# LoRA conditioning and a top-2 mixture of experts on one core: operands laid out by the host, packed W, and a new order of x and closing products

## The chip, the cores and the metric

The kernel runs on 1 core of one Trainium2 chip. Times are device microseconds of that core; a kernel's time is the median of its runs. Profile figures are of one profiled execution.

## The reference

For each of 8 batches of 256 tokens with 1024 columns, x goes through an adapter of rank 16 chosen by an id, the result h through a gate and all 8 experts, of which the two best gate values count, softmaxed; the sum is added to x. All is float32.

```python
Bx = einsum('bni,bri->bnr', x, B[ids])          # x (8,256,1024), B (8,16,1024)
h = einsum('bnr,bor->bno', Bx, A[ids])          # A (8,1024,16)
gate_logits = einsum('bsh,he->bse', h, gate_w)  # gate_w (1024,8)
top_vals, top_idx = top_k(gate_logits, 2)
w_e = scatter(softmax(top_vals), top_idx)       # zero for the other six
out = einsum('bseo,bse->bso', einsum('bsh,eho->bseo', h, expert_w), w_e)
return x + out                                  # expert_w (8,1024,1024)
```

## The kernel before

Since h has rank 16, the kernel never forms it. It computes M[a, e] = A[a]^T W[e] for all adapters and experts (128 rows: 8 adapters by 16 ranks; per step one expert and one block of 512 output columns), and Bx and the gate values of each batch. G, 128 columns per token, is Bx times each expert's weight; a closing product of G (turned) with the M of the batch's adapter gives the output of one batch and block, which VectorE adds to x.

**Steps.** There are 16 steps: block 0 with experts 0 to 7, block 1 with experts 0 to 7. A step is 8 matmuls of 128x512 (`experts_product`, line 579, each shown as two passes) into one of four PSUM banks. W comes in halves of 1 MB over SP's queue into four slots; a load waits until the slot was used (`W_used`). A pair of steps is copied from PSUM into `M_sb` in pieces of 32 or 16 partitions: `whole` (line 182) and `first_half` (line 187), the odd adapters by ScalarE, the even ones by VectorE, four copies each per step. A step of even number waits for the copies of the pair two before it.

**x.** In block 0 a batch of x (1 MB, tokens on the partitions) arrives between the W loads. TensorE turns it in 16 transposes per batch (line 594), ScalarE and VectorE copy the result from PSUM to `xT`, and ScalarE keeps x in `x_keep` (line 357). Then comes `BxT_product` (line 608): 8 matmuls packed four side by side, with `BG_now`, the batch's adapter and gate columns, staged by GpSimd. One step later `Bx_transposes` (line 617), routing on VectorE (lines 472 to 505, with one exponential on ScalarE), and `g_transposes` (line 624). The order of a step of block 0 is: half of the x transposes, Bx transposes, 4 matmuls of the step, the other x transposes, 4 matmuls, G transposes, BxT product.

**Closing products** (`final`, line 658): two matmuls of 128x512 for each batch and block, 16 in all, with `GT_now` staged by ScalarE (line 366) and the adapter number read by TensorE from `ids_sb` (line 652). Those of block 0 begin after step 10: one each after steps 10 to 15, then batches 6 and 7, during which the last pair is copied, then the eight of block 1. VectorE adds (line 531); stores go out per batch and block, the last ones in tiles.

**Start.** A (0.5 MB) is turned by copies into `A_T` (two orders); gate times A and a transpose give AG (lines 675, 681); W's first half product waits for its data; between steps 0 and 1 come 16 small matmuls (lines 693, 694) that turn B and make BG, copied by ScalarE. SP's queue carries A, W of step 0, B, W of step 1, x 0 and so on in this order.

Of the kernel before, what the change touches and what calls it, by code (L numbers as in the profile page):

```python
# [4 lines left out]

P = 128
Q = 32
# [5 lines left out]
AX_X = mybir.AxisListType.X  # L35
TOP = 2
LANES8 = 8
DMA = 16
ROUTE_OPS = 15
GAP_OP = 5  # L40
AG_STEPS = 2
LAG = 2
BEGIN = 2
WARM_UP = 7
KEEP_WARM = 2


def adaln_ffn(nc, x, ids, A, B, gate_w, W, out):
    NB, S, D = x.shape
    NA, H, R = A.shape  # L50
    E, _, O = W.shape
    J = S // P
    C = D // P
    CG = C // 2
    K = H // P
    HALF = K // 2
    N = 512
    BLOCKS = O // N
# [5 lines left out]
    assert RG <= Q and C % QUADS == 0  # L64
    assert NA * R == P and E * R == P and 2 * R == Q and NB == E and E == LANES8 and J == 2 and BLOCKS == 2

    x_dram = x.rearrange("b (p j) i -> p b j i", j=J)
    out_dram = out.rearrange("b (p j) o -> p b j o", j=J)
    A_dram = A.rearrange("a (p k) r -> p a (k r)", k=K)
    W_dram = W.rearrange("e (p k) o -> p e k o", k=K)  # L70
    gate_dram = gate_w.rearrange("(p k) e -> p k e", k=K)

    with ExitStack() as ctx:
# [9 lines left out]

# [10 lines left out]
        A_sb = sb("A_sb", [P, NA, K * R])  # L94
        A_T = [sb(f"A_T{v}", [P, K, P]) for v in range(2)]
        B_sb = sb("B_sb", [P, D])
        gate_sb = sb("gate_sb", [P, K, E])
        gate_wide = sb("gate_wide", [P, K, Q])
        AG = sb("AG", [P, E])
        AG_T = sb("AG_T", [P, P])  # L100
        BG = sb("BG", [P, NA, C, Q])
        BG_now = [sb(f"BG_now{q}", [P, C, Q]) for q in range(2)]
        W_sb = [sb(f"W_sb{n}", [P, HALF, N]) for n in range(4)]
        M_sb = sb("M_sb", [P, BLOCKS * NA, N])

        x_in = [sb(f"x_in{q}", [P, J, D]) for q in range(2)]
        x_keep = sb("x_keep", [P, NB, J, D])
        xT = sb("xT", [P, C, J * P])
        BxT = sb("BxT", [P, J * P])
# [11 lines left out]
        GT = sb("GT", [P, NB, J * P])  # L121
        GT_now = [sb(f"GT_now{q}", [P, J, P]) for q in range(2)]

        ps_P = bank("ps_P", [P, BANKS, N])
        ps_X = [bank(f"ps_X{g}", [P, N]) for g in range(2)]
        ps_B = [bank(f"ps_B{q}", [P, N]) for q in range(2)]
        BX_AT = J * P
        ps_F = [ps_X, ps_B]
        BG_banks = (ps_P[:, 2, :], ps_P[:, 3, :], ps_B[1], ps_B[0])

        A_landed = sem("A_landed")
        B_landed = sem("B_landed")
        ids_landed = sem("ids_landed")
        gate_landed = sem("gate_landed")
        x_landed = [sem(f"x_landed{q}") for q in range(2)]
        W_landed = [sem(f"W_landed{n}") for n in range(4)]
        W_begun = sem("W_begun")
# [3 lines left out]
        A_turned = [sem(f"A_turned{half}") for half in range(2)]  # L141
        tables = sem("tables")
        gate_widened = sem("gate_widened")
        AG_T_done = sem("AG_T_done")
        AG_T_copied = sem("AG_T_copied")
# [3 lines left out]
        xT_done = sem("xT_done")  # L149
        xT_copied = [sem(f"xT_copied{g}") for g in range(2)]  # L150
# [3 lines left out]
        x_kept = sem("x_kept")  # L154
# [5 lines left out]
        GT_staged = sem("GT_staged")  # L160
        W_used = sem("W_used")
        slots_freed = sem("slots_freed")
# [8 lines left out]

# [11 lines left out]
        def store_tile(engine, b, j):  # L189

            columns = slice(N, 2 * N)
            engine.dma_start(out_dram[:, b, j, columns], x_keep[:, b, j, columns]).then_inc(stored[1], DMA)

        def store(engine, b, blk):
            columns = slice(blk * N, (blk + 1) * N)
            engine.dma_start(out_dram[:, bass.ds(b, 1), :, columns].rearrange("p b j n -> p (b j) n"),
                             x_keep[:, bass.ds(b, 1), :, columns].rearrange("p b j n -> p (b j) n")
                             ).then_inc(stored[blk], DMA)

        def turn_A(copy, half, version):  # L200
            chunks = slice(half * HALF, (half + 1) * HALF)
            if version == 0:
                copy(A_T[0][:, chunks, :].rearrange("p k (a r) -> p k a r", a=NA),
                     A_sb[:].rearrange("p a (k r) -> p k a r", k=K)[:, chunks]).then_inc(A_turned[half], 1)
            else:
                swapped = A_T[1][:].rearrange("p k (j h r) -> p k j h r", h=2, r=R)
                given = A_sb[:].rearrange("p (j h) (k r) -> p k j h r", h=2, k=K)
                for h in range(2):
                    copy(swapped[:, chunks, :, h, :], given[:, chunks, :, 1 - h, :]).then_inc(A_turned[half], 1)

        @block.sync
        def _(sp):
            def place(trip, q):

                step = trip * 2 + q
                return step & (E - 1), ((step >> (E.bit_length() - 1)) & (BLOCKS - 1)) * N

            def load_W(e, column, q, half):
                n = 2 * q + half
                sp.dma_start(W_sb[n][:],  # L220
                             W_dram[:, bass.ds(e, 1), half * HALF:(half + 1) * HALF, bass.ds(column, N)]
                             .rearrange("p e k o -> p (e k) o")).then_inc(W_landed[n], DMA)

            def load_x(b, q):
                sp.dma_start(x_in[q][:], x_dram[:, bass.ds(b, 1)].rearrange("p b j i -> p (b j) i")
                             ).then_inc(x_landed[q], DMA)
# [525 lines left out]
```

## Time and profile before

| | us |
|---|---|
| median of 3 runs | 183.94 (183.76 to 183.97) |
| span of the profiled execution (its own time is not given apart) | 182.4 |
| TensorE busy | 172.8 |
| VectorE busy | 96.0 |
| ScalarE busy | 81.6 |
| GpSimd busy | 5.5 |
| HBM read / written | 43.03 / 8.39 MB |

PE is TensorE, PEld its weight loads, DVE VectorE, ACT ScalarE, POOL GpSimd, SPq and ACTq the queues that issue DMAs. Busy time is the union of an engine's instructions, and passes of TensorE overlap in it; the chain that ended last counts each stretch of time once, from what released it.

### The profile page before, as it was taken

The page shows a single profiled execution, that of the slowest core. Times are in us where ns is not written, and L with a number is a line of the kernel's source. Part 1 is how long each engine was busy: PE and PEld are TensorE (multiplying, and loading weights), DVE is VectorE, ACT ScalarE, POOL GpSimd, SP SyncE. Part 2 cuts the span into 40 slices and gives each one's busy share as a digit, 9 for nine tenths or more (in the row PEclk, how much of TensorE's full clock was granted, in tenths as well). Part 3 has the DMA queues.
Part 4 walks back from the last instruction along what each step waited for, and adds up shares of the span by engine and source line. Part 5 has one row for each costly group of instructions (what it writes and reads, how often), then busy time and mean ns, then how long its engine had stood idle before and what let it go on. Part 6 is the DMA issues. An engine that isn't in the chain of part 4 may idle for free.

```text
span 182.4 us, 2457 instructions
## 1 busy us (share of the span) xinstructions
PE 172.8 (95%) x667; PEld 86.7 (48%) x668; DVE 96.0 (53%) x261; ACT 81.6 (45%) x145; POOL 5.5 (3%) x24
## 2 busy tenths in 40 slices
PE   6599999999999999999999999999999999989990
PEld 6337545555554555555554444444444444424430
DVE  0400035839294765939399287309432941496871
ACT  2303255739374665739374546009202932481200
POOL 4000100000000000000000000000000000000000
PEclk9999999999999999999999999999999999999999
DMA  4899998999888889879978789959998963037787
GB/s 118 309 396 406 408 383 293 350 343 337 338 285 285 314 298 337 339 260 338 304 247 238 226 239 274 328 151 264 380 347 244 273 263 115 0 117 283 296 327 242
DMA packets 23927, 51.50 MB, mean 282 GB/s; under 512 B 1264, under 2 KB 2288, under 8 KB 22896
## 3 DMA queue, kind: packets, MB, share of 16 engines
q1 hardware_dynamic: 22544, 49.29, 78.3%
q10 hardware_dynamic: 1376, 2.13, 3.2%
q8 instruction: 3, 0.05, 0.1%
q14 instruction: 4, 0.03, 0.0%
HBM read 43.03 MB, written 8.39 MB: 282 GB/s over the span
## 4 chain that ended last, share of the span: by engine, by line
PE 88%; DMA 5%; ACT 2%; SPq 1%; issue 0%; DVE 0%; DVEq 0%
PE ps_P L579 59%; PE ps_X L594 8%; PE ps_B L658 7%; PE ps_X L658 7%; DMA W_sb<-W_dram 5%; PE ps_B L608 4%; PE ps_B L624 1%; PE ps_B L617 1%; ACT M_sb L187 1%; ACT M_sb L182 1%; DVE x_keep L531 0%; PE ps_P L694 0%; PE ps_B L694 0%; SPq L247 0%; SPq L248 0%
## 5 line engine op out<-in xcount | busy, mean ns | idle before, releaser
L579 PE MATMUL ps_P<-W_sb,A_T 128*128 128x512 f32 x256 | 115.0, 595 | 1.3 <-DMA W_sb<-W_dram 1.3
L579 PEld LDWEIGHTS ps_P<-W_sb,A_T 128*128 128x128 f32 x256 | 46.9, 190 | 53.9 <-issue 51.1
L182 ACT COPY M_sb<-ps_P 32x512 f32<-32x512 f32 x35 | 20.2, 576 | 31.7 <-PE ps_P L579 31.3
L454 DVE COPY xT<-ps_X 128x512 f32<-128x512 f32 x16 | 11.1, 692 | 38.3 <-PE ps_X L594 38.1
L182 DVE COPY M_sb<-ps_P 32x512 f32<-32x512 f32 x29 | 19.9, 686 | 19.5 <-PE ps_P L579 19.1
L187 DVE COPY M_sb<-ps_P 16x512 f32<-16x512 f32 x31 | 21.2, 686 | 0.5
L187 ACT COPY M_sb<-ps_P 16x512 f32<-16x512 f32 x33 | 19.0, 577 | 0.6
L594 PEld LDWEIGHTS ps_X<-ident,x_in 128*128 128x128 f32 x128 | 14.4, 141 | 7.6 <-issue 7.6
L594 PE MATMUL ps_X<-ident,x_in 128*128 128x128 f32 x128 | 17.0, 276 | 0.0
L531 DVE TENSOR_TENSOR x_keep<-x_keep,ps_X 128x512 f32<-128x512 f32 (+1 forms) x16 | 10.9, 686 | 9.8 <-PE ps_X L658 9.3
L658 PE MATMUL ps_B<-M_sb,GT_now 128*128 x32 | 15.1, 595 | 0.7 <-ACT GT_now L366 0.7
L658 PE MATMUL ps_X<-M_sb,GT_now 128*128 x32 | 15.1, 595 | 0.2 <-issue 0.2
L357 ACT COPY x_keep<-x_in 128x2048 f32<-128x2048 f32 x8 | 15.2, 1902 | 0.0
L329 ACT COPY xT<-ps_X 128x512 f32<-128x512 f32 x16 | 9.4, 586 | 7.4 <-PE ps_X L594 6.5
L531 DVE TENSOR_TENSOR x_keep<-x_keep,ps_B 128x512 f32<-128x512 f32 (+1 forms) x16 | 10.7, 686 | 1.8 <-PE ps_B L658 1.1
L366 ACT COPY GT_now<-GT 128x256 f32<-128x256 f32 x16 | 6.5, 404 | 9.1 <-PE ps_B L658 4.5
L658 PEld LDWEIGHTS ps_B<-M_sb,GT_now 128*128 128x128 f32 x32 | 6.0, 190 | 8.7 <-issue 7.5
L658 PEld LDWEIGHTS ps_X<-M_sb,GT_now 128*128 128x128 f32 x32 | 6.0, 190 | 8.2 <-issue 7.2
L349 ACT COPY GT<-ps_B 128x256 f32<-128x256 f32 x8 | 3.0, 373 | 13.2 <-PE ps_B L624 13.2
L608 PE MATMUL ps_B<-xT,BG_now 128*32 128x256 f32 x128 | 8.6, 385 | 0.0
L353 ACT ACTIVATE exp_gap<-gap 128x2 f32<-128x2 f32 x8 | 1.6, 203 | 11.0 <-DVE gap L478 11.0
L361 ACT COPY BxT<-ps_B 128x256 f32<-128x256 f32 x8 | 3.0, 372 | 6.0 <-PE ps_B L608 6.0
(66 smaller groups left out, 68.5 us busy)
## 6 DMA issues: line engine op xcount, KB each, us to landing
W_sb<-W_dram SPq DMA_DIRECT2D x31, 1024.0 KB, 8.5
x_in<-x_dram SPq DMA_DIRECT2D x8, 1024.0 KB, 5.5
out_dram<-x_keep SPq DMA_DIRECT2D x10, 512.0 KB, 3.1
out_dram<-x_keep ACTq DMA_DIRECT2D x4, 512.0 KB, 7.2
W_sb<-W_dram SPq DMA_DIRECT2D x2, 512.0 KB, 7.2
out_dram<-x_keep SPq DMA_DIRECT2D x4, 256.0 KB, 3.5
A_sb<-A_dram SPq DMA_DIRECT2D x1, 512.0 KB, 4.4
B_sb<-B_dram SPq DMA_DIRECT2D x1, 512.0 KB, 10.5
```

What stands on the lines that cost most here:

```text
L182: return copy(M_sb[Q * i:Q * i + Q, blk * NA + 2 * j + odd_adapter, :], ps_P[Q * j:Q * j + Q, n, :])
L187: return copy(M_sb[Q * i:Q * i + R, blk * NA + 2 * j + odd_adapter, :], ps_P[Q * j:Q * j + R, n, :])
L329: nc.scalar.copy(xT[:, 0:CG, j * P:(j + 1) * P], ps_X[0][:].rearrange("p (c t) -> p c t", c=CG)).then_inc(xT_copied[0], 1)
L349: nc.scalar.copy(GT[:, b, :], ps_B[b % 2][:, 0:J * P]).then_inc(GT_copied, 1)
L357: nc.scalar.copy(x_keep[:, b, :, :], x_in[b % 2][:]).then_inc(x_kept, 1)
L366: nc.scalar.copy(GT_now[u % 2][:].rearrange("p j t -> p (j t)"), GT[:, u % NB, :]).then_inc(GT_staged, 1)
L454: nc.vector.tensor_copy(xT[:, CG:, j * P:(j + 1) * P], ps_X[1][:].rearrange("p (c t) -> p c t", c=CG)).then_inc(xT_copied[1], 1)
L531: nc.vector.tensor_tensor(v, v, ps_F[q][j][:], ALU.add).then_inc(F_added, 1)
L579: last = nc.tensor.matmul(out_bank, A_T[q][:, kk, :], W_sb[n][:, k, :], start=(kk == 0), stop=(kk == K - 1))
L594: last = nc.tensor.transpose(ps_X[g][:, c * P:(c + 1) * P], x_in[q][:, j, cc * P:(cc + 1) * P], ident[:])
L608: part = nc.tensor.matmul(ps_B[q][n * Q:(n + 1) * Q, 0:J * P], BG_now[q][:, c, :], xT[:, c, :], start=(c < QUADS), stop=(c >= C - QUADS), ...
L658: nc.tensor.matmul(ps_F[q][j][:], GT_now[q][:, j, :], M_sb[:, bass.ds(a + blk * NA, 1), :].rearrange("p b n -> p (b n)"), start=True, stop ...
```

## The change

The host now gives every operand in the order in which SBUF holds it, and the output comes back turned and is put in order by the host.

- x arrives with columns on the partitions (128, batch, 8 chunks, 256 tokens), straight into `x_keep`; the x transposes, `xT`, `x_in` and the copies are gone, and `x_keep` is the moving operand of `BxT_product`. A partition's rows of one batch lie 64 KB apart in memory, and 8 KB are contiguous.
- W is packed by block and expert: 8 KB contiguous per partition and half (2 KB pieces before), eight slots instead of four. Step 0's W comes in five parts, A in three on ScalarE's queue.
- A comes in the order of `A_T[0]`; VectorE makes the swapped one. B comes twice (rows, and turned: `BT_sb`). The gate product takes 8 matmuls behind step 0, AG_own is made by VectorE, then `BG_product` takes 8.
- GpSimd stages `BG_now` in two copies, from `BT_sb` and `BG`.
- The BxT product of batch b stands behind step b + 1, as before. Bx transposes stand behind the second matmul of the next step.
- Closing products: four matmuls of 128x256 per batch and block, M as weights (`M_now`, 128x512, staged by ScalarE, which reads the adapter number), GT moving. The first comes after step 9, six by step 14, none after step 15; v = 6 and 7 come behind step 15, then the eight of block 1. v counts batch and block.
- Loops of TensorE, SP, GpSimd and VectorE are written out. Stores of block 1 are per batch, the last in two; v 5 to 7 are stored by ScalarE's queue.

```diff
-WARM_UP = 7
-KEEP_WARM = 2
...
+WARM_UP = 5
+SLOTS = 8
+FIRST_X = 1
+FIRST_FINAL = 9
+EARLY = 6
...
+        def F_banks(v):
+            return ps_X if v < EARLY or (v - EARLY) % 2 else ps_B
+        def x_after(step):
+            b = step - FIRST_X
+            return b if 0 <= b < NB else None
+        def final_after(step):
+            v = step - FIRST_FINAL
+            return v if 0 <= v < EARLY else None
+        def store(engine, b, blk, first=0, count=CB):
+            chunks = slice(blk * CB + first, blk * CB + first + count)
+            engine.dma_start(out_dram[:, b, chunks, :], x_keep[:, b, chunks, :]).then_inc(stored[blk], DMA)
...
+            def load_W(step, half):
+                h = 2 * step + half
+                if h >= SLOTS:
+                    sp.wait_ge(W_used, h - SLOTS + 1)
+                sp.dma_start(W_sb[h % SLOTS][:], W_dram[step // E, step % E, :, half * HALF:(half + 1) * HALF, :]
+                             ).then_inc(W_landed[h % SLOTS], DMA)
+            def load_W_part(n, step, half, begin, end):
+                sp.dma_start(W_sb[2 * step + half][:, begin:end, :],
+                             W_dram[0, step, :, half * HALF + begin:half * HALF + end, :]).then_inc(W_first[n], DMA)
+            load_W_part(0, 0, 0, 0, 1)
+            load_W_part(1, 0, 0, 1, 2)
+            load_W_part(2, 0, 0, 2, HALF)
+            load_W_part(3, 0, 1, 0, 2)
+            load_W_part(4, 0, 1, 2, HALF)
+            sp.dma_start(B_sb[:], B_rows).then_inc(B_landed, DMA)
+            sp.dma_start(BT_sb[:], B_cols).then_inc(BT_landed, DMA)
+            for step in range(1, STEPS):
+                for half in range(2):
+                    load_W(step, half)
+                b = x_after(step)
+                if b is not None:
+                    sp.dma_start(x_keep[:, b, :, :], x_dram[:, b, :, :]).then_inc(x_landed[b], DMA)
...
+            pool.wait_ge(BT_landed, DMA)
+            pool.wait_ge(BG_copied, 1)
+            for b in range(NB):
+                q = b % 2
+                a = pool.value_load(ids_sb[0:1, b:b + 1], min_val=0, max_val=NA - 1)
+                if b >= 2:
+                    pool.wait_ge(BxT_done, (b - 1) * QUADS)
+                nc.gpsimd.tensor_copy(BG_now[q][:, :, 0:R], BT_sb[:, bass.ds(a, 1), :, :]
+                                      .rearrange("p a c r -> p (a c) r")).then_inc(BG_staged, 1)
+                nc.gpsimd.tensor_copy(BG_now[q][:, :, R:RG], BG[:, :, bass.ds(a, 1), :]
+                                      .rearrange("p c a e -> p (c a) e")).then_inc(BG_staged, 1)
...
+            act.dma_start(A_T[0][:, 0:1, :], A_dram[:, 0:1, :]).then_inc(A_landed[0], DMA)
+            act.dma_start(A_T[0][:, 1:2, :], A_dram[:, 1:2, :]).then_inc(A_landed[1], DMA)
+            act.dma_start(A_T[0][:, 2:, :], A_dram[:, 2:, :]).then_inc(A_landed[2], DMA)
...
+            def stage_M(v):
+                b, blk = v % NB, v // NB
+                a = act.value_load(ids_sb[0:1, b:b + 1], min_val=0, max_val=NA - 1)
+                if v >= 2:
+                    act.wait_ge(F_done, (v - 1) * FB)
+                nc.scalar.copy(M_now[v % 2][:], M_sb[:, bass.ds(a + blk * NA, 1), :].rearrange("p b n -> p (b n)")
+                               ).then_inc(M_staged, 1)
+            act.wait_ge(BG_done, 1)
+            nc.scalar.copy(BG[:].rearrange("p c a e -> p (c a e)"), ps_X[1][:]).then_inc(BG_copied, 1)
+            act.wait_ge(ids_landed, DMA)
+            for step in range(STEPS):
+                b = x_after(step - 1)
+                if b is not None:
+                    copy_BxT(b)
+                odd_adapters_after(step - 1)
+                if b is not None:
+                    exps(b)
+                v = final_after(step)
+                if v is not None:
+                    if v == 0:
+                        act.wait_ge(odd_rows, E)
+                        act.wait_ge(even_rows, E)
+                    stage_M(v)
+                    if v >= 1:
+                        act.wait_ge(F_added, v * FB)
+                        store(act, v - 1, 0)
+                if b is not None:
+                    copy_GT(b)
...
+            stage_M(EARLY)
+            act.wait_ge(F_added, EARLY * FB)
+            store(act, EARLY - 1, 0)
             act.wait_ge(W_used, 4 * pair + 4)
             for j in range(1, PAIRS):
                 whole(nc.scalar.copy, pair, j, 0).then_inc(last_wholes, 1)
+            stage_M(EARLY + 1)
             act.wait_ge(odd_rows, 2 * pair + 1)
             for j in range(1, PAIRS):
                 first_half(nc.scalar.copy, pair, j, 1)
-            stage_GT(NB - LAG + 1)
             act.wait_ge(last_wholes, PAIRS - 1)
             for j in range(2, PAIRS):
                 last = first_half(nc.scalar.copy, pair, j, 0)
             last.then_inc(odd_rows, 1)
-            for u in range(NB, 2 * NB):
-                stage_GT(u)
+            act.wait_ge(odd_rows, STEPS)
+            act.wait_ge(even_rows, STEPS)
+            for v in range(NB, 2 * NB):
+                stage_M(v)
+                if EARLY <= v - 3 < NB:
+                    act.wait_ge(F_added, (v - 2) * FB)
+                    store(act, v - 3, 0)
...
+            swapped = A_T[1][:].rearrange("p k (j h r) -> p k j h r", h=2, r=R)
+            given = A_T[0][:].rearrange("p k (j h r) -> p k j h r", h=2, r=R)
+            for h in range(2):
+                nc.vector.tensor_copy(swapped[:, :, :, h, :], given[:, :, :, 1 - h, :]).then_inc(A_swapped, 1)
...
+            for step in range(STEPS):
+                b = x_after(step - 1)
+                if b is not None:
+                    route(b)
+                even_adapters_after(step - 1)
+                v = final_after(step - 1)
+                if v is not None:
+                    add(v)
...
             for j in range(2):
                 last = first_half(nc.vector.tensor_copy, last_pair, j, 0)
             last.then_inc(even_rows, 1)
-            add(NB - LAG - 1, (NB - LAG - 1) % 2, 0)
-            for u in range(NB - LAG, NB):
-                add(u, u % 2, 0)
-            with dve.Fori(PAIRS, 2 * PAIRS) as trip:
-                for q in range(2):
-                    add(trip * 2 + q, q, 1)
+            for v in range(EARLY, 2 * NB):
...
+            def experts_product(step, begin, end):
+                n = step % BANKS
+                for kk in range(begin, end):
+                    half, k = kk // HALF, kk % HALF
+                    slot, use = (2 * step + half) % SLOTS, (2 * step + half) // SLOTS
+                    if step == 0:
+                        if kk <= 2:
+                            pe.wait_ge(A_landed[kk], DMA)
+                            pe.wait_ge(W_first[kk], DMA)
+                        elif k == 0:
+                            pe.wait_ge(W_first[3], DMA)
+                        elif half == 1 and k == 2:
+                            pe.wait_ge(W_first[4], DMA)
+                    elif k == 0:
+                        pe.wait_ge(W_landed[slot], (use + (0 if slot < 2 else 1)) * DMA)
+                    ins = nc.tensor.matmul(ps_P[:, n, :], A_T[step % 2][:, kk, :], W_sb[slot][:, k, :],
+                                           start=(kk == 0), stop=(kk == K - 1))
+                    if k == HALF - 1:
+                        ins.then_inc(W_used, 1)
...
+            def final(v):
+                b = v % NB
+                pe.wait_ge(M_staged, v + 1)
+                banks = F_banks(v)
+                if v == EARLY:
+                    pe.wait_ge(GT_copied, NB)
+                for g in range(FB):
+                    if 1 <= v < EARLY:
+                        pe.wait_ge(F_added, (v - 1) * FB + g + 1)
+                    elif v > EARLY:
+                        pe.wait_ge(F_added, (v - 2) * FB + g + 1)
+                    for c in range(CF):
+                        cc = g * CF + c
+                        last = nc.tensor.matmul(banks[g][:, c * S:(c + 1) * S], M_now[v % 2][:, cc * P:(cc + 1) * P],
+                                                GT[:, b, :], start=True, stop=True)
+                    last.then_inc(F_done, 1)
...
+            def gate_product():
+                pe.wait_ge(gate_landed, DMA)
+                for k in range(K):
+                    last = nc.tensor.matmul(ps_X[0][:, 0:E], A_T[0][:, k, :], gate_sb[:, k, :],
+                                            start=(k == 0), stop=(k == K - 1))
+                last.then_inc(AG_done, 1)
+            def BG_product():
+                pe.wait_ge(B_landed, DMA)
+                pe.wait_ge(tables, 5)
+                for c in range(C):
+                    last = nc.tensor.matmul(ps_X[1][:, c * NA * E:(c + 1) * NA * E], B_sb[:, c * P:(c + 1) * P],
+                                            AG_own[:].rearrange("p a e -> p (a e)"), start=True, stop=True)
+                last.then_inc(BG_done, 1)
...
+            for step in range(STEPS):
+                if step == 1:
+                    pe.wait_ge(A_swapped, 2)
+                if step >= BANKS and step % 2 == 0:
+                    pe.wait_ge(odd_rows, step - 2)
+                    pe.wait_ge(even_rows, step - 2)
+                b = x_after(step - 1)
+                experts_product(step, 0, 2)
+                if b is not None:
+                    Bx_transposes(b)
+                experts_product(step, 2, K)
+                if step == 0:
+                    gate_product()
+                if step == FIRST_X - 1:
+                    BG_product()
+                if b is not None:
+                    g_transposes(b)
+                b = x_after(step)
+                if b is not None:
+                    BxT_product(b)
+                v = final_after(step)
+                if v is not None:
+                    if v == 0:
+                        pe.wait_ge(GT_copied, EARLY)
+                    final(v)
+            for v in range(EARLY, 2 * NB):
+                final(v)
...
+    given = {"x": np.transpose(np.reshape(x, (NB, S, C, P)), (3, 0, 2, 1)),
+             "ids": itok_B_3_7,
+             "A": np.transpose(np.reshape(L0_cond_A, (NA, P, K, R)), (1, 2, 0, 3)).reshape(P, K, NA * R),
+             "B_rows": np.reshape(L0_cond_B, (NA * R, D)),
+             "B_cols": np.transpose(np.reshape(L0_cond_B, (NA, R, C, P)), (3, 0, 2, 1)),
+             "gate_w": np.reshape(L0_ffn_gate_w, (P, K, E)),
+             "W": np.transpose(np.reshape(L0_ffn_expert_w, (E, P, K, O // N, N)), (3, 0, 1, 2, 4))}
```

## Rows read from the trace of the kernel before

**Rows 1.** The page: span, TensorE's total, packets by size
```profile
span 182.4 us, 2457 instructions
...
PE 172.8 (95%) x667; PEld 86.7 (48%) x668; DVE 96.0 (53%) x261; ACT 81.6 (45%) x145; POOL 5.5 (3%) x24
...
DMA packets 23927, 51.50 MB, mean 282 GB/s; under 512 B 1264, under 2 KB 2288, under 8 KB 22896
```

**Rows 2.** Page's groups: out<-in, shapes, count | busy us, mean ns | idle
```profile
L579 PE MATMUL ps_P<-W_sb,A_T 128*128 128x512 f32 x256 | 115.0, 595 | 1.3 <-DMA W_sb<-W_dram 1.3
...
L594 PE MATMUL ps_X<-ident,x_in 128*128 128x128 f32 x128 | 17.0, 276 | 0.0
...
L357 ACT COPY x_keep<-x_in 128x2048 f32<-128x2048 f32 x8 | 15.2, 1902 | 0.0
...
L366 ACT COPY GT_now<-GT 128x256 f32<-128x256 f32 x16 | 6.5, 404 | 9.1 <-PE ps_B L658 4.5
```

**Rows 3.** Timeline, TensorE's start: start us, us, engine line op, count [idle before]
```profile
1.64 3.36 PE L665 MATMUL ps_X<-ident 128*128 128x128 f32 x14 [1.64 <-POOL ident L277]
...
12.34 3.70 PE L579 MATMUL ps_P<-W_sb,A_T 128*128 128x512 f32 x8 [0.35 <-DMA W_sb<-W_dram]
```

**Rows 4.** Chain that ended last, block 0: start us, us, engine, line, count
```profile
16.15 0.17 PE ps_P L694 x2
...
18.32 3.49 PE ps_P L579 x8
...
67.87 0.22 PE ps_B L624 x2
68.09 1.00 PE ps_B L608 x16
69.09 1.02 PE ps_X L594 x8
...
70.33 3.55 PE ps_P L579 x8
73.89 0.87 PE ps_X L594 x8
...
99.99 3.63 PE ps_P L579 x8
```

**Rows 5.** Timeline of VectorE and ScalarE in one step of block 0
```profile
70.76 0.35 DVE L472 TENSOR_REDUCE Bx<-ps_B 128x48 f32<-128x192 f32 x1
...
71.84 2.34 ACT L182 COPY M_sb<-ps_P 32x512 f32<-32x512 f32 x4
...
73.22 0.49 DVE L505 TENSOR_TENSOR G<-Bx,w_e 128x128 f32<-128x128 f32 x2
...
73.75 2.79 DVE L182 COPY M_sb<-ps_P 32x512 f32<-32x512 f32 x4
```

**Rows 6.** Chain that ended last, from the last expert product on
```profile
150.41 6.88 PE ps_P L579 x16
...
161.43 1.98 PE ps_B L658 x4
...
163.60 1.98 PE ps_X L658 x4
165.58 1.72 PE ps_B L658 x4
...
177.74 0.69 DVE x_keep L531
```

**Rows 7.** Stretches: window and us, busy by engine, clock, DMA share, GB/s
```profile
0.00:8.00 8.00, 4.77 (x35) 4.12 (x36) 1.33 (x6) 2.78 (x5) 2.26 (x16) 1.00 0.57 186
8.00:26.00 18.00, 17.36 (x71) 9.69 (x72) 2.09 (x6) 3.87 (x11) 0.81 (x2) 1.00 1.04 400
70.00:76.00 6.00, 6.00 (x24) 3.23 (x22) 5.46 (x23) 4.45 (x8) 0.40 (x1) 1.00 1.00 364
```

**Rows 8.** Instructions that read ids_sb: ns min/median/max, first and last start
```profile
L652 PEldq TENSOR_LOAD <-ids_sb x16: 304/500/918, 107.1 to 173.7; - x16
```

More of the change, by code:

```diff
@@ L63, in adaln_ffn @@
     QUADS = P // Q
-    assert RG <= Q and C % QUADS == 0
+    CB = N // P
+    FB = 2
+    CF = CB // FB
+    assert RG <= Q and C % QUADS == 0 and CF * S == N
     assert NA * R == P and E * R == P and 2 * R == Q and NB == E and E == LANES8 and J == 2 and BLOCKS == 2
[L67 to L71, printed above, removed]
     with ExitStack() as ctx:
@@ L140, in adaln_ffn @@
         consts_made = sem("consts_made")
[L141 removed]
+        A_swapped = sem("A_swapped")
         tables = sem("tables")
[L143 to L145 removed]
         AG_done = sem("AG_done")
@@ L218, in load_W @@
[L218 to L226, printed above, removed]
@@ L471, in route @@
                 parts = ps_B[q][:, BX_AT:].rearrange("p (j n m) -> p j m n", j=J, n=QUADS)
-                step(nc.vector.tensor_reduce(Bx[q][:], parts[:, :, 0:RG, :], AX_X, ALU.add))
+                step(nc.vector.tensor_reduce(Bx[q][:], parts[:, :, 0:RG, :], mybir.AxisListType.X, ALU.add))
                 steps_done()
@@ L556, in _ @@
             last.then_inc(even_rows, 1)
-            add(NB - LAG - 1, (NB - LAG - 1) % 2, 0)
-            for u in range(NB - LAG, NB):
-                add(u, u % 2, 0)
-            with dve.Fori(PAIRS, 2 * PAIRS) as trip:
-                for q in range(2):
-                    add(trip * 2 + q, q, 1)
+            for v in range(EARLY, 2 * NB):
+                add(v)
         @block.tensor
         def _(pe):
-            def experts_product(trip, q, half, waits, begin=0, end=HALF):
-                n = 2 * q + half
-                out_bank = ps_P[:, bass.ds((trip & 1) * 2 + q, 1), :].rearrange("p b n -> p (b n)")
-                if waits and (q, half) == (0, 0):
-                    pe.wait_ge(odd_rows, trip * 2 - 2)
-                    pe.wait_ge(even_rows, trip * 2 - 2)
-                if end == HALF:
-                    pe.wait_ge(W_landed[n], trip * DMA + DMA)
-                for k in range(begin, end):
-                    kk = half * HALF + k
-                    last = nc.tensor.matmul(out_bank, A_T[q][:, kk, :], W_sb[n][:, k, :],
-                                            start=(kk == 0), stop=(kk == K - 1))
-                if end == HALF:
-                    last.then_inc(W_used, 1)
@@ L605, in BxT_product @@
+            def BxT_product(b):
+                q = b % 2
+                pe.wait_ge(BG_staged, 2 * b + 2)
+                pe.wait_ge(x_landed[b], DMA)
+                if b >= 2:
                     pe.wait_ge(GT_copied, b - 1)
```

378 lines of the change are left out of this document (69 added, 309 removed).

## Prediction

> **What bounds the kernel now.** I read the page's totals first, then its costliest groups, then the chain that ended last, then the timelines of VectorE and ScalarE around that chain, and last the DMA rate by stretch. TensorE is busy 172.8 of 182.4 us [rows 1]. The groups show what it does: 256 passes of expert products (each 128x512 product is two), 128 x transposes, the rest small [rows 2]. The chain turns that into a ledger: from 18.32 us on it lies on TensorE almost without a break to 177.61, the end of the last closing product [rows 4, 6]. Busy shares mislead where passes overlap (17.0 us for the transposes), so I take every TensorE price from the chain: 6.87 us per expert product (16 passes), 1.00 for a BxT product, 0.22 for a pair of small transposes, 1.72 for a closing product of one batch and block [rows 4, 6]. After 177.61 comes one addition and the last store, 4.8 us to the span's end, the same in both kernels. The span is 182.4; the median of the runs is 183.94, so 1.54 us lie around the span, and I add them at the end.
>
> **Part by part.**
>
> *x transposes go* (x arrives with its columns on the partitions). The chain has 16 groups of eight in them: the first two 0.87, then seven pairs of 1.02 and 0.87 [rows 4], 1.74 + 7 x 1.89 = 14.97 us, all on the path. Their PSUM copies (0.59 on ScalarE), the x_keep copies (1.90) and the VectorE ones go too; these lay beside TensorE and give only slack. **-15.0.**
>
> *A cost that the transposes hid.* A full-width group right behind a BxT product (32-column weights) pays extra: the transposes 1.02 instead of 0.87, and the one expert product that already follows a BxT 3.63 instead of 3.44 for its first half [rows 4]. Now expert or closing work follows all eight, seven new ones at 0.19: **+1.3** (ends 0 and 1.5).
>
> *Start.* The bytes up to the end of step 0 are the same (A 0.52 MB, W 2.10). DMA had moved 186 GB/s x 8 us = 1.49 MB by 8 us and 400 GB/s from there [rows 7]; the second half of W 0, byte 2.62 MB in the queue, was used at 12.34 [rows 3], when 3.2 MB had moved. So data is usable 0.58 MB behind the curve. By that curve products 3 and 4 of step 0 can start at 9.65, 5 and 6 at 11.0, 7 and 8 at 12.3; at 0.86 each TensorE runs from 9.65 to 14.8. Then the gate product and the BG product, 8 small matmuls each, at 0.17 as in the chain's pairs of passes [rows 4]: 1.36 + 1.36, and between them TensorE to VectorE and back, 0.6. Step 1 starts at 18.1 (its W half: 3.67 + 1.05 + 0.58 MB, at 17.5), against 18.32: **-0.2**. Packing step 0 earlier is nearly used up by the dependent pair behind it. Ends: 17.1, if the slow first 8 us (the 1,024 packets of 512 B, A's, go [rows 1]) get 1 us better; 20, if step 0 is at the lower clock for a while. The trace shows the second: the 14 first passes of 128 columns took 3.36 us, 0.24 each [rows 3], where later transposes take 0.11, so they ran at about 1.2 and not 2.4 GHz, although the granted clock column says 1.00. Ten such passes now end at about 4, and TensorE then waits for data; before, it waited under 1 us at a time.
>
> *Supply in block 0.* A step takes 6.87 + 0.44 + 1.00 + 0.19 = 8.50 us instead of 10.3, and needs 3.15 MB. x 7, needed after step 8, is byte 28.84 MB; with the lag the curve gives 8 + 27.9/0.400 = 77.8 us, TensorE comes at 18.1 + 6.87 + 1.00 + 6 x 8.50 + 7.50 = 84.5. So **0**, as long as DMA holds 365 GB/s; eight W slots instead of four are what lets it run ahead. Unhidden it would cost the difference (a rival below).
>
> *Rows ready for even steps.* Steps 4, 6 and 8 wait until VectorE has copied the pair before. Bx transposes now come 1.72 us into a step; VectorE's routing runs 70.76 to 73.71, the copies 2.79 behind it [rows 5]. That is 1.72 + 0.22 + 0.15 + 2.95 + 2.79 = 7.8, before 8.50. ScalarE's four copies (2.34) end before the exponential is wanted. **0**, slack 0.7.
>
> *First closing product after step 9, not 10.* It needs all of M's first block, and now also a staged M_now. Step 9 is 7.5 us long; VectorE routes batch 7 and only then copies the last first halves, done at 7.85 as above. ScalarE then loads the adapter number (0.30 to 0.92 on TensorE's queue, median 0.50 [rows 8]; no row shows one on ScalarE, so I take the median), copies 128x512 (0.61, between 0.40 for 256 and 1.90 for 2048 columns [rows 2]) and hands over, 0.13: 9.1. With 0.26 for a first pass whose weights were not loaded ahead (1.98 against 1.72 [rows 6]): **+1.9** (1.2 to 2.5). Before, the same rows had a full step more.
>
> *Two held for the end, not three.* Behind step 15 the chain waited for ScalarE: three copies, three more, staging, product 7 with a gap, then the last two copies [rows 6]; product 8 began 6.3 us after step 15's end, and three closing products lay in between. Now six are done before and two lie there. ScalarE: 3 x 0.59, load 0.5, M_now 0.61, 5 x 0.59, load 0.5, M_now 0.61, handover 0.13: 7.2. One product of 1.72 has moved ahead, its cover is gone, the wait is 0.9 longer: **+2.6** (2.2 to 3.4). The two ScalarE stores queued behind staging (v 9, 10) find 1 us of slack per product. From there additions (two of 0.69) and staging (about 1.1) stay under 1.72.
>
> *Closing products as 4 of 256 columns instead of 2 of 512*: 128 passes for 64, same columns. Weight loads take 0.19 and a pass 0.215; transposes keep 0.11 a pass. **+0.2** (0 to 3). GT_now copies go; nobody waited but product 7. *Loops unrolled*: three half products like the one of 3.55 [rows 4] exceed 3.44 by 0.5 in all and may lose it, **-0.4** (0 to -0.5). GpSimd's two smaller copies per batch, B's second layout (0.52 MB, counted above) and the wider store rows lie beside the path: 0.
>
> Sum: -15.0 + 1.3 - 0.2 + 1.9 + 2.6 + 0.2 - 0.4 = -9.6. Span 172.8, time **174.3**.
>
> **Rivals.**
> 1. *DMA sets block 0's pace.* For: in a backlog in the middle, 70 to 76 us, it moved 364 GB/s, not 400, and packets of 8 KB replace 2 KB without a row saying what that does here. Against: 400 held for 18 us, the queue is now never empty, and the bursts' later parts reach it. At 350 GB/s x 7 lands at 87.7, +3.2: 177.5. It decides below 365. The Trainium skill, DMA: Bandwidth & Descriptors, Specifications, gives about 358 GB/s as one core's limit from HBM; by it, an estimate, x 7 would come at 85.9 and the time at 175.7, but here 400 were measured for 18 us, so this trace does not agree.
> 2. *Slower: the new layout of x in memory.* A partition's rows of one batch now lie 64 KB apart (8 KB before); W's lay 32 KB apart and came at 400 [rows 7]. If x moved at half that, 5.24 us a batch, x 7 would land at 20.15 + 8 x 5.24 + 7 x 5.24 = 98.8, 14.3 after TensorE wants it: 188.6. It passes the time of before from 4.7 us a batch on (224 GB/s). The same skill page, Latency and other measured facts, has copies at 207 GB/s with a row pitch of 512 KiB and fewer at larger powers of two; for 64 KB it says nothing, and no row here shows it.
> 3. *VectorE late*: routing, now 1.7 us later in each step, misses the even steps. If it runs 1.5 us longer than counted, three steps and the first closing product slip 0.8 to 1.5: 177.5. Against: slack 0.7, and the same instructions.
> 4. *Start at the lower clock*: two more products of step 0 at half speed: +1.7, 176.
> 5. *Cheaper hand-overs and start*: step 1 at 17.1, number loads at 0.3, no cost behind BxT: 171.6.
> 6. *The layouts are no gain because the path moves elsewhere* would need 9.6 us of new waits; only 2 has a row-sized price for it.
>
> **How the numbers follow.** Forecast 0.59; rivals 1: 0.12, 2: 0.05, 3: 0.05, 4: 0.07, 5: 0.10, anything near no change 0.02. The time is the forecast's, 174.3. Low 171.5 takes in rival 5; high 178 takes in 1, 3 and 4; left out are rival 2, no change, and the tails. Within 0.2% is what measuring this kernel can't tell from no change. Faster 0.93, same 0.01, slower 0.06.
>
> **What would show it.** No x transposes; from step 2 to 8 steps 8.5 us apart, with the half product behind BxT at 3.6; step 1 at 18; VectorE's copies of a step ending at 7.8 of 8.5; a gap of about 1.7 us ahead of the first closing product, put down to staging M_now; two gaps, near 1.3 and 2.2 us, behind step 15; closing products at 1.72; DMA at 400 GB/s until about 30 us, then throttled by slots. Wrong would make it: TensorE waiting for x or W after step 2, closing products near 2 us, or first passes at 0.86.

## The result, and the profile after

The changed kernel ran at a median of 177.24 us (174.71 to 179.74, 4 runs), the old one beside it at 183.95: faster, by a ratio of 0.950 (0.947 to 0.953) over the runs in which TensorE's clock was little disturbed. Two of the four runs were near 174.8 us (spans 173.0 and 173.1, mean granted clock 0.99) and two near 179.7 (177.9 and 178.0, 0.959). A later series of the same kernel gave 173.02 us as the median of six runs, four of them with spans of 171.0 to 171.4 and a clock of 1.00: ratio 0.943 (0.939 to 0.947). The forecast was 174.3 us.

The page of the changed kernel, of an execution at clock 0.959:

```profile
span 177.9 us, 1814 instructions
...
PE 165.7 (93%) x586; PEld 89.5 (50%) x586; DVE 85.4 (48%) x243; ACT 58.0 (33%) x110; POOL 5.6 (3%) x30
...
PE   6798999999999999999996899999999999849992
...
PEclk9998589999999999999999699999999999996998
...
GB/s 133 387 420 416 429 422 411 429 422 416 424 422 418 422 426 413 424 424 418 420 298 271 204 136 286 309 295 271 0 122 0 118 13 105 0 55 262 273 321 271
```

TensorE is still 93% busy. But the PEclk row, all nines before, has three holes while TensorE works: slices 4 to 6, 23 and 37 (a slice is 4.4 us). The chain of the same execution (start us, us, engine, tile, line, passes) shows what stands there:

```profile
13.90 1.70 PE ps_X L519 x16
...
16.06 3.31 PE ps_X L527 x16
19.38 8.91 PE ps_P L461 x16
28.29 1.00 PE ps_B L474 x16
...
36.80 1.00 PE ps_B L474 x16
37.80 1.91 PE ps_P L461 x4
...
98.50 3.58 PE ps_X L508 x8
102.07 6.87 PE ps_P L461 x16
108.94 1.73 PE ps_X L508 x8
...
158.67 2.72 PE ps_B L508 x8
161.39 2.69 PE ps_X L508 x8
164.08 1.73 PE ps_B L508 x8
...
174.47 0.69 DVE x_keep L420
```

A whole expert product takes 6.87 at 102.07, as in [rows 6], but 8.91 at 19.38; the first closing product 3.58 where an execution without a fall has 1.97; the first two of block 1 2.7 each instead of 1.99 and 1.73. Stretches of the same execution (window, us, busy by engine, granted clock, DMA share, GB/s):

```profile
12.00:16.00 4.00, 3.58 (x21) 2.51 (x19) 0.42 (x2) 0.00 (x0) 0.00 (x0) 1.00 1.03 429
16.00:20.00 4.00, 3.94 (x17) 3.58 (x18) 0.00 (x0) 0.58 (x1) 0.00 (x0) 0.55 1.01 422
...
96.00:98.00 2.00, 0.32 (x3) 0.08 (x1) 1.94 (x4) 0.27 (x1) 0.00 (x0) 1.00 0.89 287
98.00:100.00 2.00, 1.50 (x4) 1.26 (x5) 1.58 (x3) 1.95 (x5) 0.00 (x0) 0.59 0.97 377
160.00:162.00 2.00, 2.00 (x6) 1.59 (x5) 1.10 (x2) 0.48 (x1) 0.00 (x0) 0.50 0.41 166
```

At 16:20, 98:100 and 160:162 the clock is near 0.5, that is 1.2 GHz instead of 2.4. What TensorE did before each: the gate product, 16 passes of 8 columns, and a wait of 0.5 us; a wait of 2.2 us; waits of 0.8 and 2.3 us.

An execution of the later series without any fall shows the path alone:

```profile
15.99 1.97 PE ps_X L527 x16
17.96 6.92 PE ps_P L461 x16
...
95.09 1.97 PE ps_X L508 x8
...
153.65 1.99 PE ps_B L508 x8
...
166.01 1.74 PE ps_X L508 x8
```

Step 1 begins at 17.96, the last closing product ends at 167.75, the span is 171.2. The steps of block 0 are 8.51 us apart (36.80 less 28.29), with 1.91 for the four passes right behind a BxT product, where four passes elsewhere take 1.72. The first closing product in the timeline of the first execution, that of 177.9 us:

```profile
94.00 2.80 DVE L138 COPY M_sb<-ps_P 16x512 f32<-16x512 f32 x4
...
97.73 0.62 ACT L267 COPY M_now<-M_sb 128x512 f32 x1 [5.68 <-DVE M_sb L138]
...
98.50 3.58 PE L508 MATMUL ps_X<-GT,M_now 128*128 128x256 f32 x8 [2.17 <-ACT M_now L267]
```

VectorE's copies end at 96.80, ScalarE reads the adapter number and stages M_now, and TensorE, ready at 96.3, has been idle for 2.17 us. The two waits behind step 15, in the same execution:

```profile
154.41 1.99 PE L508 MATMUL ps_X<-GT,M_now 128*128 128x256 f32 x8 [0.78 <-ACT M_now L267]
...
158.67 2.72 PE L508 MATMUL ps_B<-GT,M_now 128*128 128x256 f32 x8 [2.26 <-ACT M_now L267]
```

### The profile page after: what moved, and what is told of

The parts are those of the page before. It is cut to its first block, busy times and chain, and to the rows that moved or that the text cites. A ratio compares the mean times of both kernels' runs of the same rounds, so it can differ in the third digit from the quotient of the medians.

```text
span 177.9 us, 1814 instructions
## 1 busy us (share of the span) xinstructions
PE 165.7 (93%) x586; PEld 89.5 (50%) x586; DVE 85.4 (48%) x243; ACT 58.0 (33%) x110; POOL 5.6 (3%) x30
## 4 chain that ended last, share of the span: by engine, by line
PE 85%; DMA 4%; DVE 4%; ACT 3%; ACTq 1%; issue 1%; DVEq 0%
PE ps_P L461 60%; PE ps_X L508 11%; PE ps_B L474 4%; PE ps_B L508 4%; DMA A_T<-A_dram 4%; PE ps_X L527 2%; DVE M_sb L138 2%; ACT M_sb L138 1%; ACT M_now L267 1%; PE ps_B L483 1%; PE ps_X L519 1%; PE ps_B L491 1%; ACT M_sb L133 1%; ACTq L264 1%; DVE x_keep L420 0%
## 5 line engine op out<-in xcount | busy, mean ns | idle before, releaser
L461 PE MATMUL ps_P<-W_sb,A_T 128*128 128x512 f32 x256 | 118.0, 609 | 1.5 <-DMA A_T<-A_dram 1.5
L508 PE MATMUL ps_X<-GT,M_now 128*128 128x256 f32 x88 | 23.6, 416 | 3.0 <-ACT M_now L267 3.0
L508 PEld LDWEIGHTS ps_X<-GT,M_now 128*128 128x128 f32 x88 | 18.5, 213 | 8.6 <-issue 4.8
L420 DVE TENSOR_TENSOR x_keep<-x_keep,ps_X 128x512 f32<-128x512 f32 x22 | 14.9, 686 | 14.2 <-PE ps_X L508 14.1
L267 ACT COPY M_now<-M_sb 128x512 f32 x16 | 9.9, 617 | 15.3 <-DVE M_sb L138 5.7
L508 PE MATMUL ps_B<-GT,M_now 128*128 128x256 f32 x40 | 10.3, 403 | 2.3 <-ACT M_now L267 2.3
L508 PEld LDWEIGHTS ps_B<-GT,M_now 128*128 128x128 f32 x40 | 7.8, 197 | 4.2 <-ACT M_now L267 2.7
L420 DVE TENSOR_TENSOR x_keep<-x_keep,ps_B 128x512 f32<-128x512 f32 x10 | 6.8, 687 | 4.7 <-PE ps_B L508 4.7
L474 PE MATMUL ps_B<-x_keep,BG_now 128*32 128x256 f32 x128 | 8.6, 385 | 0.0
L474 PEld LDWEIGHTS ps_B<-x_keep,BG_now 128*32 128x32 f32 x128 | 3.3, 109 | 3.3 <-issue 1.9
```

The lines of the kernel that those rows point to most:

```text
L267: nc.scalar.copy(M_now[v % 2][:], M_sb[:, bass.ds(a + blk * NA, 1), :].rearrange("p b n -> p (b n)")).then_inc(M_staged, 1)
L420: nc.vector.tensor_tensor(kept, kept, F_banks(v)[g][:], ALU.add).then_inc(F_added, 1)
L461: ins = nc.tensor.matmul(ps_P[:, n, :], A_T[step % 2][:, kk, :], W_sb[slot][:, k, :], start=(kk == 0), stop=(kk == K - 1))
L474: part = nc.tensor.matmul(ps_B[q][n * Q:(n + 1) * Q, 0:S], BG_now[q][:, c, :], x_keep[:, b, c, :], start=(c < QUADS), stop=(c >= C - QUADS ...
L508: last = nc.tensor.matmul(banks[g][:, c * S:(c + 1) * S], M_now[v % 2][:, cc * P:(cc + 1) * P], GT[:, b, :], start=True, stop=True)
```

## The experiments

Spans below are compared without clock falls where a kernel had such a run.

**The changed kernel again** (no edit).

> The changed kernel as it is, to see how often TensorE's granted clock falls to its lower level and where. My theory: it falls only behind the places where TensorE has just waited or run tiny products (gate and BG product near 16 us, the wait for M_now ahead of the first closing product near 96 us, the two waits behind step 15), each fall costs 1.7 to 2 us, and runs differ by how many of them happen; so spans lie near 171.3 plus 1.7 per fall (173.0 with one, 178 with all). Rival: the clock falls have nothing to do with those places; then they would stand in the middle of the expert products too.

Median 173.02 us; spans 171.0, 171.1, 171.2, 171.4 at clock 1.00, 173.3 at 0.99, 178.0 at 0.959. The slowest span, 178.0, is where "all falls" was expected. In the two profiles with a long fall at the start (the first one above and that of the transposes below) it begins at the same place, 0.6 to 0.8 us behind the gate product. It lasts 6.8 us and costs 3.3 (3.31 for 1.97 and 8.91 for 6.92), more than the 1.7 to 2 expected. The two waits behind step 15 had one fall between them, not two. No fall stood in the middle of the expert products, as the rival would have it. These are traces of single executions; where the falls of the other runs stood was not traced.

**Three closing products held, first after step 10.**

```diff
-FIRST_FINAL = 9
-EARLY = 6
+FIRST_FINAL = 10
+EARLY = 5
...
+            stage_M(EARLY + 1)
             act.wait_ge(W_used, 4 * pair + 4)
...
-            stage_M(EARLY + 1)
+            stage_M(EARLY + 2)
```

> Closing products after steps 10 to 14 (five), three held for the end. My theory: the wait of 2.2 us ahead of the first closing product goes, and with it the clock fall behind it; in the tail product 7's wait of 0.8 and about 0.7 of product 8's 2.3 us are covered by the third held product, less the 1.7 it takes: nothing else moves. 2.2 + 1.5 us faster than the changed kernel with the same number of falls, a span of 168 to 170. Rival (the first closing product's wait is not on the path, because VectorE and ScalarE give it back later): under 1 us faster.

169.81 us, ratio 0.922 (0.919 to 0.924); spans 167.7 to 167.9 in four runs, 171.0 in two (clock 0.977). 3.4 us less than the changed kernel (167.8 for 171.2). The next run gives the tail's part of it as 1.6; the other 1.8 are the wait, so it is on the path and the rival is out. Not all of it was won:

```profile
92.72 0.22 PE ps_B L492 x2
...
93.51 7.10 PE ps_P L462 x16
100.61 1.73 PE ps_X L509 x8
```

Step 10 now begins 0.57 us behind the G transposes (92.94): it waits for the same first halves, a step of even number needing the rows.

**Three held, first after step 9** (the same with FIRST_FINAL = 9: only the tail differs from the changed kernel).

> Closing products after steps 9 to 13 (five), three held for the end: only the tail part of the run before. My theory: the wait after step 9 stays at 2.2 us, the tail gives 1.5 us; a span 1.5 us under the changed kernel's at the same clock. Rival: ScalarE's chain behind step 15 alone sets when block 1's first closing product starts, so holding one more product gives its whole 1.7 us; and if the tail has no cost at all, no change.

Spans of 169.5 in the two runs with a clock above 0.99, 171.3 to 174.7 in four: 1.6 us less. The total doesn't tell 1.5 from 1.7, but the trace does: product 8 begins 6.8 us behind step 15's end, against 6.7 in the changed kernel. ScalarE's chain alone sets it, as the rival had it, and the product held is worth its whole 1.73.

**Fillers in the idle times.** The edit shown is the one ahead of the first closing product.

```diff
+            def fillers(bank, products):
+                for _ in range(products):
+                    nc.tensor.matmul(bank[:, 0:P], ident[:], ident[:], start=True, stop=True)
...
+                        fillers(ps_X[0], 9)
                     final(v)
```

> The changed kernel with products of the identity by itself that nobody reads in TensorE's idle times: three more warm-up products, 5 while step 0 waits for A's third part, 3 between gate and BG product, 9 ahead of the first closing product, 3 and 9 in the waits behind step 15. They take no longer than the waits. My theory: the waits stay, but the clock no longer falls behind them: a span near 171.5 in every run. Rival (the falls come from elsewhere): the spans scatter as before, or 1 to 2 us are added because the fillers themselves run at the lower clock.

Spans 171.1 to 171.7 in four runs, 175.1 and 175.2 (0.979) in two. The path is unchanged, as it should be: where TensorE waited 2.17 us, 18 passes now take 2.17. But two of six runs still lost 3.8 us, so the theory in this form fell. The fillers had left one suspect as it was: the gate product's stretch. The slow runs were not traced, so that these two had their fall there is not shown.

**Tiny products in the middle**, in the variant "best" below, in whose five runs the clock did not fall. Each of the 20 matmuls is two passes.

```diff
+                if step == 5:
+                    for _ in range(20):
+                        nc.tensor.matmul(ps_X[0][:, 0:8], ident[:], ident[:, 0:8], start=True, stop=True)
                 experts_product(step, 0, 2)
```

> The spread variant (span 167.7 to 168.7, clock never down) with 20 matmuls of 8 columns ahead of step 5, results unread; a gate-like stretch in the middle of a kernel that never loses its clock. Each of their 40 passes should take the gate product's 0.106 us: 4.2 us more. My theory: TensorE counts as idle in them, and the granted clock falls behind them in some or all runs, which costs another 1.7 to 3.4. Rival: only waiting lowers the clock, and tiny matmuls without a gap do not: exactly 4.2 us more, clock 1.00.

**The control**, `0:128` instead of `0:8`.

> The control: the same with 128 columns in each of the 20 matmuls. The passes take 0.107 us each: 4.3 us more, as many instructions, as many weight loads, the same place. Both theories expect no clock fall here: 172.0 to 173.

With 8 columns: clock 0.977 to 0.990 in all four runs, spans 174.1 to 175.8. With 128: at least 0.998 in all four, 172.4 to 173.2. The chains, first 8, then 128 columns:

```profile
50.43 1.00 PE ps_B L486 x16
51.43 5.36 PE ps_X L558 x40
56.78 3.61 PE ps_P L469 x4
...
60.83 5.71 PE ps_P L469 x12
```

```profile
50.36 1.00 PE ps_B L486 x16
51.36 4.66 PE ps_X L558 x40
56.02 1.72 PE ps_P L469 x4
57.74 0.22 PE ps_B L495 x2
57.96 5.15 PE ps_P L469 x12
```

and the stretch behind the tiny ones:

```profile
52.00:54.00 2.00, 2.00 (x20) 2.00 (x19) 0.00 (x0) 1.97 (x4) 0.18 (x2) 1.00 1.01 422
...
56.00:58.00 2.00, 2.00 (x6) 1.45 (x7) 0.00 (x0) 0.00 (x0) 0.00 (x0) 0.50 1.01 418
58.00:60.00 2.00, 2.00 (x3) 0.57 (x2) 0.00 (x0) 0.00 (x0) 0.00 (x0) 0.50 1.02 426
```

TensorE was busy without a gap by the profile (2.00 of 2.00 us), and its clock fell to half, from 55.0 us on, while the tiny passes still ran. Not only waiting lowers it: these forty passes of 8 columns did too, and as many of 128 columns in the same place did not. This was expected, and the rival is out. The gate product is 16 such passes, 1.70 us, with a wait behind it; that it takes the clock down by itself is argued from this, not shown.

**Gate and BG product spread.**

```diff
+                    if step == 0 and 2 <= kk < 6:
+                        gate_product(2 * kk - 4, 2 * kk - 2)
+                    if step == 1 and kk < 4:
+                        BG_product(2 * kk, 2 * kk + 2)
```

> The changed kernel with the gate product's 8 small matmuls laid two behind each of step 0's third to sixth matmul, and the BG product's 8 laid two behind each of step 1's first four. Theory: the clock fall of 6.8 us that some runs have from 16 us on follows the stretch of tiny gate matmuls and the wait for VectorE behind them; with these spread it no longer happens, so no run is near 178 (a fall there cost 3.4), and 0.5 us of waiting goes: spans of 170.5, plus 1.7 for each fall at step 9 and behind step 15. Rival: the fall comes from the waits for data in step 0, and stays.

Spans 171.1, four of 172.7 to 172.8 (0.986 to 0.990), 174.4 (0.976). No run near 178, but no gain without a fall either: the gate's data landed at 9.72 us and held step 0 up. Spans 1.6 above 171.1, as one short fall would make them, stay in four runs, as expected, since both waits are still there.

Over all runs: in the seven kernels with the gate product in one piece 14 of 40 runs had a mean clock of 0.98 or less; in the three with it spread and shorter waits ("best", its mended form, and the control) none of 14. That comparison changes two things at once. The wait of 2.2 us gone and the gate in one piece (three held, first after step 10): 2 of 6 (0.977 and 0.976), though its longest wait behind step 15 is 1.34 us, shorter than the 1.7 of "best" and the control. That speaks for the gate. But with only the gate spread, and the long waits left, it was 1 of 6 (0.976). With so few runs, and no trace of these, the share of each isn't shown. The old kernel belongs to the picture: in the 31 runs of it beside these series the clock was never below 0.988.

**"Best": three held, spread, copies shared.** ScalarE and VectorE take six each of the last pair's twelve copies (8 and 4 before), and two adapter numbers are read ahead.

> Spread start, closing products after steps 10 to 14 with three held, and the last pair's twelve copies behind step 15 split six and six between ScalarE and VectorE (eight and four before), adapter numbers of the two staged M's loaded ahead. Theory: 167.7 of the variant that only holds three, less 0.5 at the start, less 1.5 to 2 at the tail, where product 8 starts right behind the third held one; no long wait is left, so the clock never falls: spans of 165.2 to 166 in every run. Rival: VectorE, with two more copies, adds late, and the tail gives under 0.7.

169.78 us (spans 167.7 to 168.7, clock at least 0.998 in five runs), ratio 0.921. The clock part holds, the time misses by 2. The timeline shows why:

```profile
145.75 2.80 DVE L138 COPY M_sb<-ps_P 16x512 f32<-16x512 f32 x4
...
148.58 1.29 DVE L426 TENSOR_TENSOR x_keep<-x_keep,ps_B 128x512 f32<-128x512 f32 x2
...
149.42 1.97 PE L520 MATMUL ps_B<-GT,M_now 128*128 128x256 f32 x8 [1.69 <-DVE x_keep L426]
```

VectorE's copies now end at 148.55, and only then does it add product 5, in whose banks product 7 must write. TensorE waits 1.69 us for a bank instead of for M: the rival's reason, more copies make VectorE late. At the start step 1 waited for W until 16.7. So "no long wait is left" did not come true either, and yet the clock stayed up in all five runs.

**Both mended.**

```diff
-            return ps_X if v < EARLY or (v - EARLY) % 2 else ps_B
+            late = (ps_B, ps_X, (ps_P[:, 0, :], ps_P[:, 1, :]))
+            return ps_X if v < EARLY else late[(v - EARLY) % 3]
...
+                    if step == 0 and 4 <= kk < 8:
+                        gate_product(2 * kk - 8, 2 * kk - 6)
+                    if step == 1 and 1 <= kk < 5:
+                        BG_product(2 * kk - 2, 2 * kk)
```

> The variant with spread start and three held, mended in the two places where its trace showed new waits: product 7 waited for the PSUM banks of product 5, whose addition VectorE did only behind its copies (from product 5 on three pairs of banks now take turns, the third in the first two banks of the experts' products), and the gate product waited for its data at 9.7 us (now behind step 0's fifth to eighth matmul, the BG product behind step 1's second to fifth, and B's second layout loaded behind step 1's first half of W). Theory: 1.5 to 1.7 us less at the tail and 1 us less at the start than the 167.7 to 168.7 of that variant: a span of 165 to 166, no clock fall. Rival: the tail's copies set the end whatever the banks do: 0.7 us less at most.

167.75 us (167.60 to 167.99), ratio to the old kernel 0.911 (0.909 to 0.913), spans 165.9 to 166.3, clock at least 0.999 in every run: the fastest of all.

```profile
135.94 6.88 PE ps_P L471 x16
...
148.45 1.99 PE ps_B L527 x8
...
160.80 1.74 PE ps_X L527 x8
```

Against the profile of "best" product 8 begins 5.6 us behind step 15's end (142.82) instead of 7.1, and step 1 ends at 24.1 instead of 25.6: 1.5 us each, the first as expected, the second more than the 1 expected. So the rival is out. Against the changed kernel it is 5.6 for 6.7, of which three products of 1.73 cover all but 0.45, and 0.75 at the start.

**The transposes back**, alone.

```diff
+            def turns():
+                for c in range(C):
+                    nc.tensor.transpose(ps_X[0][:, (c % CB) * P:(c % CB + 1) * P], B_sb[:, c * P:(c + 1) * P], ident[:])
```

> The changed kernel with 16 transposes of 128x128 (of B's rows, results unread) back in each of the eight steps that have an x, in the places where x was turned before: only their time on TensorE, nothing else of the old way. My theory (15.0 us all on the path): the changed kernel's 171.1 us without clock falls plus 15.0, less 1.3 since the transposes take over the extra behind the BxT product: a span of 184 to 186, above the old kernel's 182, whose waits at the tail are shorter. Rival (something else, DMA or VectorE, is near to setting block 0's pace): clearly less than 13 us are added.

The run without a fall had a span of 184.7, 13.6 more than 171.1; expected were 13.7. The transposes' whole price was on the path, and nothing else set block 0's pace in the changed kernel. (All four runs: 184.7 to 192.5.)

**Four W slots.**

> The changed kernel with four W slots instead of eight. My prediction held that the eight slots let DMA run ahead. Theory: with four, a step's three transfers (3.15 MB) are asked for only as slots come free, and at the 364 GB/s measured in the old kernel's bursts take 8.6 us against a step of 8.5, so TensorE waits a little in each step of block 0: 1 to 5 us slower. Rival: the lead of two steps is enough, and the time is the same within 0.5 us.

Spans 171.1 and 171.3 without a fall: the same. The theory fell; a lead of two steps is enough. The slots did hold the transfers back, but late and at no cost:

```profile
26.00:60.00 34.00, 34.00 (x145) 15.30 (x145) 21.40 (x88) 12.82 (x28) 1.90 (x8) 1.00 1.02 416
60.00:90.00 30.00, 30.00 (x120) 13.57 (x121) 18.27 (x82) 12.63 (x27) 0.95 (x4) 1.00 0.85 317
```

With eight slots the second stretch moved 421 GB/s; TensorE was busy through all of it either way.

**W unpacked**: pieces of 2 KB, read from the old layout.

> The changed kernel with W in memory as it was before: pieces of 2 KB instead of 8 KB, all else the same. The changed kernel moved 420 GB/s from 8 to 90 us, the old one 400 from 8 to 26. Theory: the packing gives the 20 GB/s, and they are worth nothing, since x of the last batch lands 15 us before it is wanted: within 0.5 us of the changed kernel, at about 400 GB/s. Rival: the rate comes from the deeper queue (eight slots), and stays at 420; or the start, which waits for data, gets slower by 0.5 to 1 us.

Spans 171.6, 171.6 and 171.8 without a fall: 0.5 more. The stretch from 26 to 60 us of the unpacked and of the changed kernel:

```profile
26.00:60.00 34.00, 34.00 (x152) 15.30 (x144) 21.39 (x88) 12.82 (x28) 1.90 (x8) 1.00 1.04 399
```

```profile
26.00:60.00 34.00, 34.00 (x145) 15.30 (x145) 21.39 (x88) 12.80 (x28) 1.89 (x8) 1.00 1.01 420
```

With four slots the same stretch moved 416. So in this stretch the packed layout, not the deeper queue, gives 420 instead of 399 GB/s. It has larger pieces and also puts a partition's pieces at other distances in memory; the two weren't tried apart. In block 0 that is worth nothing; the half microsecond is the start, which waits for data (380 against 421 GB/s from 8 to 26 us, step 1 at 18.38 for 17.96).

## Why the prediction was right

The path was forecast at -9.6 us of span. Between the old profile (182.4) and the one without a fall (171.2) it is -11.2. Term by term, from the two chains:

| term | forecast | measured |
|---|---|---|
| x transposes | -15.0 | -14.9 (13.6 back, and the 1.3 they hide) |
| extra behind BxT | +1.3 | +1.3 (7 x 0.19) |
| start of step 1 | -0.2 | -0.4 (17.96) |
| first closing product | +1.9 | +2.4 (2.17 idle, 0.24) |
| two held | +2.6 | +2.1 (6.7 for 6.3, and 1.73) |
| 256 columns | +0.2 | +0.15 |
| loops written out | -0.4 | -0.5 (three half products of 3.70, 3.55 and 3.60, now 3.44) |
| behind the last closing product | 0 | -1.3 |

These add up to -11.2 within rounding.

**The transposes** were all on the path: shown by putting them back. **The cost behind BxT**, read from two rows of the old chain, came out at 1.91 for 1.72 in every step. **The first closing product's wait** was where and for the reason foretold, a half microsecond longer: with its branches and checks, ScalarE's read of the adapter number and the steps around it took 0.9 (93.40 to 94.33), not 0.5. **The tail**: the gaps, 0.8 and 2.3, stand for 1.3 and 2.2; ScalarE's chain took 6.7, not 7.2; the prediction's own terms add up to 7.07. **Supply**: no wait for x or W after step 0, at 420 GB/s; the rival of a pace set by DMA did not come about, nor did that of x's 64 KB pitch (x and W together came at 420 GB/s), and VectorE's copies ended 0.1 us later than counted (7.97 us into step 8), before the step did. Two things said of the supply were wrong and cost nothing: the rate did not drop from 30 us on, it held 421 GB/s from 8 to 90 us; and the eight slots were not what kept TensorE fed, four did as well.

**"The same in both kernels"** failed: from the end of the last closing product to the span's end it was 4.8 us and is now 3.5. The last store of 256 KB was issued as before and landed sooner. From the pages' lists of issues (KB each, us to landing), old and new:

```profile
out_dram<-x_keep SPq DMA_DIRECT2D x4, 256.0 KB, 3.5
```

```profile
out_dram<-x_keep SPq DMA_DIRECT2D x2, 256.0 KB, 2.4
```

Before, four stores of 256 KB in pieces of 2 KB stood behind each other, now two behind stores with 4 KB pieces. Which of it counts was not tried.

**The clock** was the term left out of the sum. It stood among the rivals as 1.7 us in step 0, for TensorE's waiting; in the execution of 177.9 it came as 3.3 us behind the gate product, and as 1.6 and 1.7 at the two places whose waits my own sum had named. Together 6.6, nearly the whole distance to 171.2. So the agreement of 174.3 with 174.8 is partly luck, two errors that cancel: the path was 1.6 us shorter than forecast, and those runs' spans are 1.8 to 1.9 above the one without a fall. The first four runs' median, 177.2, is 2.9 above the forecast; it lies between runs with about one short fall and runs with all three. The waits were priced as waits alone; behind each of them stood a price that only some runs pay.

What stays open: why a run takes a fall or not at the same place; and whether, in the spread kernel's run at 0.976, it was two short falls or a long one, since its trace was not taken.

## What to carry to other kernels

When an edit frees the bounding engine, price what will be waited for in its place, and read what the clock does behind each such wait: here 2.2 us of idle TensorE cost up to 3.8. Be wary of many tiny matmuls in a row, and look at the granted clock of every run before comparing medians; the last kernel, with shorter waits and the tiny matmuls spread, also scattered less (167.6 to 168.0 against 172.8 to 179.8). Moving copies to the idler engine pays only if nothing that frees a bank is queued behind them there.

## What was not expected of the hardware

- Forty passes of 8 columns, back to back and without a gap, took TensorE's granted clock from 1.00 to 0.50 for 6.8 us in the profiled run (mean clock 0.977 to 0.990 over four runs); forty of 128 columns in their place left it at 1.00 (0.998 to 1.00).
- Small passes in a row, each with 128x128 weights, cost nearly the same with 8 columns and with 128: 0.106 us (1.70 for 16) and 0.12 (4.66 for 40, behind a BxT product).
- At the very start the first 128-column passes take 0.25 each (the ten up to 4 us took 2.50) although the clock column says 1.00. Later passes of the same shape take 0.11 to 0.12, so the column does not account for these first ones.
- Loads of W and x in pieces of 8 KB held 420 GB/s for 80 us; with W in pieces of 2 KB from the old layout it was 380 to 399.
